# Early gathers, waits from a list of item counts, and a 2-byte table in a graph network's kernel

### What does this kernel compute?

```python
# RGCN, R = 9 relations, both directions, 2 layers
seg  = concat([edge_type * n + edge_index[0], (edge_type + R) * n + edge_index[1]])
srcs = concat([edge_index[1], edge_index[0]])
count = segment_sum(ones, seg, 2 * R * n).reshape(2 * R, n, 1)
cnt = maximum(count, 1.0)
for l in range(2):
    agg = segment_sum(output[srcs], seg, 2 * R * n).reshape(2 * R, n, -1)
    hidden = output @ W[-1] + b[-1]
    for r in range(R):
        for inv in (0, 1):
            s = r + R * inv
            hidden = 2.0 * (hidden + agg[s] @ W[s] + count[s] * b[s]) / cnt[s]
    output = relu(hidden) if l + 1 < 2 else hidden
```

### What was edited?

`EARLY` goes from 104 to 112 gathers that a layer starts in its tables stage. For the first eight groups of four gathers past the ring (chunks 128 to 159), the count of items to wait for is no longer the bound but the true count, which VectorE works out in the GCN stage, once for both layers, and GpSimd reads into registers. In the pair counts, TensorE's table of offsets and waits has 2-byte in place of 4-byte numbers, and the mask on its waits is gone.

```diff
@@ pair counts, TensorE
-                        pe.wait_ge(freed, (table[DOZEN + u % DOZEN // FOUR] & COUNTS))
+                        pe.wait_ge(freed, table[DOZEN + u % DOZEN // FOUR])
@@
-        q.item_at = c.sb("item_at", [P, ITEMS // DOZEN, ROW], I32)
+        q.item_at = c.sb("item_at", [P, ITEMS // DOZEN, ROW], U16)
@@
-EARLY = BEHIND + 14 * GROUP
+EARLY = BEHIND + U * GROUP
+NAMED = 8
@@ ring_lists, run by VectorE beside the GCN sums
+    chunk_of = tile_of[:, 0, :]
+    for g in range(NAMED):
+        upto = float(g * GROUP + GROUP - 1)
+        then(nc.vector.tensor_scalar(chunk_of, k.orders[0].chunk_of[:, :], upto, None, ALU.is_le))
+        then(nc.vector.tensor_reduce(k.named_f[:, g:g + 1], chunk_of, AX.X, ALU.add))
+    then(nc.vector.tensor_scalar(k.named[:, :], k.named_f[:, :], float(U), None, ALU.add))
@@ typed_sum_stage, GpSimd
+                if n == PLACES:
+                    named = nc.values_load_multi_w_load_instructions(
+                        k.named[0:1, 0:NAMED], engines=(mybir.EngineType.Pool,), min_val=U, max_val=C + U,
+                        skip_runtime_bounds_check_because="counts of items")[1]
                 if n % Q == 0 and n >= PLACES:
-                    last = n + Q - PLACES
-                    gp.wait_ge(multiplied, min(last + SHARED, (last // C + 1) * C) + U)
+                    last, g = n + Q - PLACES, (n - PLACES) // GROUP
+                    gp.wait_ge(multiplied, named[g] if g < NAMED else min(last + SHARED, (last // C + 1) * C) + U)
+                    if g < NAMED:
+                        nc.gpsimd.nop(nofuse=True)
@@ gnn_kernel
+            k.named = late.sb("items_of_first_chunks", [P, NAMED], U16)
+            k.named_f = late.sb("items_of_first_chunks_f", [P, NAMED])
```

### What did one profiled run look like?

The page is one execution under the profiler, slowest core; times in us unless marked ns, Lnnn a source line. Parts: engine busy times, 40 slices in busy tenths (PEclk is TensorE's granted clock), DMA queues, the critical chain, the costliest instruction groups (busy, mean ns, idle before and its releaser), DMA issues. The chain is left out here.

```text
span 4840.5 us, 59075 instructions
## 1 busy us (share of the span) xinstructions
PE 3672.8 (76%) x16872; PEld 2377.5 (49%) x16874; DVE 2428.7 (50%) x3839; ACT 927.1 (19%) x2615; POOL 2039.5 (42%) x2229
## 2 busy tenths in 40 slices
PE   5977966798999979999989667777768354444459
PEld 2544522356555535555555356666655254333345
DVE  7988989505888851111144544444446333222221
ACT  2956837323000031111121000000000000000011
POOL 0000011103777711001101767777776777777740
PEclk7988979899999989999989855555568675555569
DMA  3000015715888817446534621122226311111224
GB/s 140 0 0 0 0 67 196 244 62 211 293 292 293 296 50 242 152 156 221 197 134 151 242 62 53 53 53 53 53 53 231 104 53 53 53 53 52 53 71 164
DMA packets 168584, 593.26 MB, mean 123 GB/s; under 512 B 47568, under 2 KB 59441, under 8 KB 168060
## 3 DMA queue, kind: packets, MB, share of 16 engines
q0 software_dynamic: 97200, 308.78, 20.6%
q1 hardware_dynamic: 70854, 282.16, 16.3%
q10 hardware_dynamic: 390, 0.60, 0.0%
HBM read 445.10 MB, written 146.27 MB: 122 GB/s over the span
## 5 line engine op out<-in xcount | busy, mean ns | idle before, releaser
L2201 PE MATMUL ps_sum_rgcn<-gathered_rgcn,select_sum_rgcn 128*128 x3328 | 972.2, 442 | 492.4 <-issue 273.4
L2201 PEld LDWEIGHTS ps_sum_rgcn<-gathered_rgcn,select_sum_rgcn 128*128 128x128 f32 x3328 | 770.2, 312 | 549.2 <-issue 548.4
L2119 POOL DMA_INDIRECT gathered_rgcn<-by_dst,row x782 | 737.8, 943 | 238.3 <-issue 219.7
L2119 POOL DMA_INDIRECT gathered_rgcn<-by_src,row x574 | 541.6, 943 | 212.4 <-issue 158.2
L726 PE MATMUL ps_sum_arma<-gathered_sum_arma,select_sum_arma 128*128 128x384 f32 x1664 | 552.2, 491 | 20.3 <-DMA gathered_sum_arma<-arma,other 17.8
L712 POOL DMA_INDIRECT gathered_sum_arma<-arma,other x416 | 393.3, 946 | 392.5 <-POOLq L790 223.5
L1691 PE MATMUL ps_sum_arma<-pair_counts_sum_arma,parts_sum_arma 128*128 128x448 f16 x2625 | 520.6, 354 | 5.0 <-DMA pair_counts_sum_arma<-pairs 5.0
L726 PEld LDWEIGHTS ps_sum_arma<-gathered_sum_arma,select_sum_arma 128*128 128x128 f32 x1664 | 308.0, 190 | 264.3 <-issue 64.6
L760 DVE TENSOR_TENSOR acc_arma_end<-acc_arma_end,ps_sum_arma 128x768 f32 x416 | 396.8, 954 | 57.6 <-PE ps_sum_arma L726 37.8
L2277 DVE TENSOR_TENSOR select_sum_rgcn<-one_hot_sum_rgcn,ps_coef_sum_rgcn 128x2048 f32<-128x2048 bf16 x52 | 119.0, 2288 | 585.5 <-PE ps_sum_rgcn L2201 585.4
L2128 PE MATMUL ps_turn_sum_rgcn<-ident,one_hot_sum_rgcn 128*128 128x128 bf16 x832 | 242.8, 299 | 212.9 <-issue 184.3
(11 more groups left out here) (457 smaller groups left out, 5264.9 us busy)
## 6 DMA issues: line engine op xcount, KB each, us to landing
pair_counts_sum_arma<-pairs SPq DMA_DIRECT2D x125, 800.0 KB, 4.4
by_src<-rows_rgcn_tables SPq DMA_DIRECT2D x50, 576.0 KB, 3.8
by_dst<-rows_rgcn_tables SPq DMA_DIRECT2D x50, 576.0 KB, 3.6
exact<-whole_pairs SPq DMA_DIRECT2D x25, 800.0 KB, 3.4
pairs<-whole_pairs POOLq DMA_DIRECT2D x25, 800.0 KB, 5.2
pair_counts_sum_x<-pairs SPq DMA_DIRECT2D x25, 800.0 KB, 4.6
pair_counts_sum_gcn<-pairs SPq DMA_DIRECT2D x25, 800.0 KB, 4.5
air_counts_sum_neighbour<-pairs SPq DMA_DIRECT2D x25, 800.0 KB, 4.4
```

What stands on the lines that cost most here:

```text
L2119: nc.gpsimd.indirect_dma_start(got[:, n % PLACES, :], None, table, bass.IndirectOffsetOnAxis(ap=o.row[:, n % C:n % C + 1], axis=0)).then_i ...
L2201: nc.tensor.matmul(ps[:, bass.ds(slot, P)], select[:, parity, u, :], rows[:, bass.ds(place, D)], start=False, stop=False, skip_group_check ...
```

### What were the times without the change?

| what | value |
|---|---|
| time, median of 3 runs | 4848.43 us (4840.53 to 4850.74) |
| the profiled execution's own time | 4841.79 us |
| its span | 4840.5 us |
| mean granted TensorE clock | 0.798 |
| TensorE busy | 3672.8 us (76%) |
| VectorE busy | 2428.7 us (50%) |
| GpSimd busy | 2039.5 us (42%) |
| ScalarE busy | 927.1 us (19%) |

### What was expected?

Gathers on GpSimd were taken to bound the tables stages and layer 1's sums, TensorE's chain with VectorE layer 0's. Terms: 10.0 + 0 + 1 - 1 + 0.5 = +10.5 us, 4859 us; predicted 4858 us, within 4847 to 4866.

### Faster or slower?

Run time went up by 3.3%.

The changed kernel took 5000.65 us (median of 8 runs, 4995.98 to 5012.32) against 4841.44 us before on the same chip: a ratio of 1.0328, 95% interval 1.0316 to 1.0339, or 159 us more. The forecast was a sum of +10.5 us, given as 4858 us: the sign was right, and the measured loss is fifteen times as large.

What follows compares the result with a forecast made beforehand.

Steps and rivals of the forecast that it cites:

- the term of -1 us for the pair counts: Pair counts: TensorE's shorter scalar work helps little, as VectorE was idle for 3.8 us before its one-hots: -1.
- Tables stages, +10.0 us each: Tables stage of each layer: eight more gathers at 1.248 us at its end open the sum stage 10.0 us later.
- Layer 0, nothing given back,: Layer 0's sums: TensorE goes by its own chain with VectorE, so an earlier gather is worth nothing: +10.0 us.
- Layer 1, the 10.0 us given back, +1 us left: Layer 1's sums: GpSimd sets the end, eight fewer gathers return 10.0 us; reading counts and waits costs about +1.
- the rival way: Layer 0's sums: GpSimd's 19.50 us wait held up the layer; some 9 us net won, plus pair counts: 4837 us.
- The list's making, 0 to +1 us: GCN stage: eight compares and eight reductions fill some 8 us of the 8.9 us that VectorE waited: 0 to +1.
- the terms for the gathers and the list (+11.5 us): Both layers and GCN stage: 10.0 for layer 0, 0 for layer 1, 1 for counts and waits, 0.5 for making the list.

### Why the sign was right and the size wrong

- **The main cause of the measured outcome was not in the prediction.** In the pair counts TensorE's queue reads a row of 16 numbers into its registers for every 12 items, 48 rows in all, and the row's multiplications start only when its load is done. With 4-byte numbers a load took at least 1.10 us and 1.7 us on average; with 2-byte numbers it took at least 3.78 us and 4.9 us on average. Rows started every 7.18 us in place of 4.30 us, and the stage grew by 138 us. With the 2-byte table as the only edit the kernel took 4993.91 us, 150 us more than before; with the table and the mask put back and the rest of the change left in, it took 4856.1 us. So the table is about 147 us of the 159 us. (The stage's span alone gives 138 us; the rest is of the size by which layer 0's sums differ between traces of unchanged code.)
- **The step that failed** is the term of -1 us for the pair counts: "TensorE's shorter scalar work helps little, as VectorE was idle for 3.8 us". VectorE was nearly always busy there, as the prediction said. But that the scalar work gets shorter was assumed: the term prices the dropped mask, and not the load, whose numbers changed in width. The work got longer, and the term came out at +138 us in the stage. A bound by another engine limits a gain, not a loss, and the queue had little to spare: outside its loads it spent 2.61 us per row before, and in most rows within 0.06 us of the least, 2.46 us. With the 2-byte table and no mask that part fell to 2.25 us while the load grew from 1.69 to 4.93 us, which makes the 2.88 us by which each row grew. Why a load often takes more than its least stays open. So does what dropping the mask alone would have given: no run dropped it over the 4-byte table.
- The trace of before held the price. ScalarE's queue loads 8 numbers of 2 bytes in the same stage at 1.92 us or more, 0.24 us for each; TensorE's loaded 16 of 4 bytes in 1.10 us, 0.07 us for each. 16 times 0.24 us is 3.8 us, and 3.78 us was measured.
- That the width of the numbers is the cause: putting the 2-byte rows at the 64-byte pitch of the old table left the load at 3.78 us, and loading the very same bytes as eight 4-byte words brought it to 0.59 us. That kernel still took 4907.16 us, some 60 us more than before: it won back about 90 of the 150 us, and the 22 more shifts and masks per row, each of which holds the queue for 0.097 us, kept the rest.
- **Tables stages, +10.0 us each** for eight more gathers at 1.248 us: right. They took 151.3 us before and 162.1 us after. With 16 early gathers fewer than before, each took 21.2 us less.
- **Layer 0, nothing given back,** because TensorE does not wait for gathers there: right, and TensorE's wait for them was 1.2 us before and 0.2 us after. That the new waits would "remove most of" GpSimd's 19.50 us wait was not: 4.09 us of waiting stayed at the same place, and 18.38 us came at chunk 160, where the eight counts end. In all GpSimd waited as long as before, 41.4 us against 37.2 us. With eight gathers fewer to do, its last gather still started 5.8 us sooner after the opening, at 858.8 us in place of 864.6 us, and the last multiplication did not: it started at 878.3 us, where four kernels with the old RGCN code show 873.5 to 880.1 us. So the rival way, that the wait had held up the layer through the last gathers and some 9 us would be won, did not happen.
- **Layer 1, the 10.0 us given back, +1 us left:** right in size (the sums took 8.4 us less in the changed kernel, 9.8 us less with the pair counts put back), but one step of the way there was left out. The prediction said that the queue "had no long wait for TensorE to lose". Eight early gathers more make one: alone, without the list of counts, they brought 9.72 us of waiting in layer 1 and gave nothing back (4867.55 us in all). The list keeps that from happening, and the prediction gave it no part in layer 1.
- **The list's making, 0 to +1 us:** right. VectorE's idle time before the last sums of the GCN stage fell from 8.9 to 0.4 us, so the sixteen operations just fitted.
- Of the sum, then, the terms for the gathers and the list (+11.5 us) met 12 us, and the term for the pair counts (-1 us) met +147 us. The forecast was slower because of the gathers, and the kernel was slower mostly because of the table, so that the sign of the whole came out right is luck for 147 of the 159 us.

### What carries over to other kernels?

Before narrowing a table that an engine's queue reads into registers, look up what a load of that width costs in the trace, on any engine, and put it against the time the queue has to spare per row; fewer bytes do not mean a shorter load. A chain may be bounded by one engine with the queue of another close behind it, so a change on the second is free only in the direction of less work. Price an operation of a queue by the time to the start of the next one, not by its own duration: here 0.097 us against 0.036 us. When a wait is shortened, look for where it goes next: here it moved 32 chunks on. Work moved ahead of a barrier pays only if the stage before it has slack and the stage after it is bounded by that work: here the tables stage had no slack and layer 0's sums were not bounded by the gathers, and moving 16 gathers the other way won 21 us.

### What did the runs show of the hardware?

Loading numbers from SBUF into an engine's registers took, in the trace of before (ns, minimum/median/maximum), for 8 and 16 numbers of 4 bytes:

```profile
L2143 PEldq TENSOR_LOAD <-look_at_late x104: 586/590/597, 2794.5 to 3638.0; - x104
L889 POOLq TENSOR_LOAD <-tiles_needed x2: 1077/1175/1273, 2637.3 to 3668.6; - x2
```

and for 8 of 2 bytes at least 1.82 us on GpSimd (after the change) and 1.92 us on ScalarE, for 16 of them 3.78 us on TensorE (after the change). So the least time goes by the number and its width: about 0.07 us for a 4-byte number, on TensorE and GpSimd, and about 0.24 us for a 2-byte one, on all three engines. The Trainium skill, "DMA: Bandwidth & Descriptors", section "Latency and other measured facts", puts the floor of a `tensor_load` at about 600 ns; the 586 ns of eight 4-byte numbers agree. The Trainium skill, "Runtime: NRT & Kernel Launch", section "Instruction fetch mechanics", puts a register load, from HBM, at about 200 ns per register even in bulk; by that the estimate for 16 would be 3.2 us, near the 2-byte load here, but the 4-byte load of 1.10 us does not go by it.

Register arithmetic in TensorE's queue held it for longer than the operations last: in the kernel that splits words, 1341 register operations of 0.032 to 0.041 us were each followed by the start of the queue's next operation 0.097 us after their own, on average.

Width is not all. Rows of 22 numbers of 4 bytes took from 1.84 to 5.24 us in the RGCN sums, before and after alike:

```profile
L2174 PEldq TENSOR_LOAD <-ring_late x208: 1843/3540/5237, 2805.3 to 4665.2; - x104
```

What part of that is the load and what a wait for the queue's earlier work stays open.
